# Two layers with 16 adapters on one core: order of the first block's operations, of fetches, of ScalarE's work and of layer 0's groups; six adapters prepared ahead of the tiles; the last tile stored from SyncE

## Chip, core and metric

The kernel runs on one core of a Trainium2 chip. The metric is the device time of one execution in microseconds (us), the median of several. All times within an execution are counted from the first instruction of its trace. TensorE (PE), VectorE (DVE), ScalarE (ACT), GpSimd (POOL) and SyncE (SP) run side by side, each in its own program order, and wait for one another on semaphores.

## What is computed

The input x is 64 sequences of 32 rows of 512 values (f32). Layer 0 adds x times an effective 512 x 512 weight, which is the weight plus a low-rank term, quantized to a codebook of 64 values, group by group. Layer 1 adds, for each sequence, its product with one of 16 adapter matrices.

```python
lora_delta = lora_B @ lora_A * (LORA_ALPHA / LORA_RANK)
cb = codebook / jnp.clip(jnp.max(jnp.abs(codebook)), 1e-08)
scale = jnp.exp(scale_log)
wg = (weight + lora_delta).reshape(O, I // GROUP, GROUP)
normalized = wg / scale
thresholds = (cb[:-1] + cb[1:]) * 0.5
idx = jnp.searchsorted(thresholds, normalized, side='left')
quantized = cb[idx]
w = jax.lax.stop_gradient(quantized - normalized) + normalized
w_q = (w * scale).reshape(O, I)
w_eff = w_q + lora_delta
return x @ w_eff.T
...
w = weight[adapter_ids]
return jnp.einsum('bsi,boi->bso', x, w)
...
x = x + _L0_cond_ref(x, L0_cond_weight, L0_cond_scale_log, condB_codebook, L0_cond_lora_A, L0_cond_lora_B)
x = x + _L1_cond_ref(x, itok_B_0_15, L1_cond_weight)
```

## The kernel before

**Data.** The 64 sequences are sorted by adapter on the chip. x arrives transposed, sequence by sequence, by gathers in that order (line 279), in four chunks of 16 sequences (c = 0 to 3), into the second halves of ring slots 4 to 7. A product in f32 is made of three products of rounded parts: high x high, low x high, high x low. The high half is a copy by ScalarE or POOL (`x_high` 499, `w0_high` 503, `w_high` 522, POOL 390), the low half a subtraction (`split_low` 269, by VectorE for weights and by POOL for x; `w0_low` 779).

**Layer 0.** The effective weight is made in four blocks m = 0 to 3 of 128 output columns, all by VectorE in turn: `normalise` (two sums, 761 and 765), eight `pick`s (741), `finish_block` (769 to 774), `w0_low`. A pick overwrites the entries of q above a step of the codebook; its mask comes from ScalarE (`masks_of`, 494), its value `val` in block 0 from a `hit` (694) that stands right ahead of it. `further_steps` is a branch taken for more than eight steps only; it uses `steps_n`, a register loaded at 698 ahead of block 0's sums. PE runs a group (m, c) as 12 matmuls (`layer0`, 879) in the order of the table `L0_ORDER`; ScalarE evicts it (`x1_out`, 512). Ahead of the first group PE runs 14 matmuls on zeros (911). Groups (m, 3) have banks of their own; groups of the chunks 0 to 2 share one bank per chunk, so each waits for the eviction of the group ahead in that bank.

**Layer 1.** Sequences of one adapter are taken four at a time as a tile; here they give 23 tiles, for the adapters 0 to 15: 1, 1, 1, 2, 1, 1, 1, 3, 3, 1, 2, 1, 2, 1, 1, 1. An adapter's weights are loaded (`load_w`, 1 MB, 472), an identity matrix is added (`eye`, 265, the residual), then ScalarE's high half and VectorE's low half follow. The ring has eight slots; slots 4 to 7 hold x's chunks first, so `load_w(4)` to `load_w(7)` stand behind the evictions of (3, 0) to (3, 3) in `last_of_chunk`. VectorE splits a tile's rows (822, 824), PE multiplies (929, 12 matmuls), ScalarE copies the result (528, 529), POOL stores it with an indirect copy (433).

**Order in the tile stage.** VectorE makes `w_low(0)` to `w_low(3)`, then for each adapter a the splits of its tiles, `eye(EYE_AFTER[a])` and `w_low(LOW_AFTER[a])`; ScalarE does the same with results, `load_w(a + 8)` and `w_high(EYE_AFTER[a])`. Before, EYE_AFTER[a] is a + 4 from a = 0, LOW_AFTER[a] is a + 1 from a = 3. At each adapter VectorE loads two registers (829, 830) for the loop's bounds.

**SP's queue.** codebook, ids, scale and w0 of block 0, then of block 1 (294, 298), then the gathers of chunk 0, half of chunk 1 (the other half on ScalarE's queue, between block 0's masks), chunks 2 and 3. POOL fetches blocks 2 and 3 after block 0's q is set.

Of the kernel before, what the change touches and what calls it, by code (L numbers as in the profile page):

```python
# [7 lines left out]
BF16 = mybir.dt.bfloat16  # L8
# [7 lines left out]
P = 128  # L16
B = 64
# [21 lines left out]
WARM = 14  # L39
# [11 lines left out]
L0_ORDER = (("all", 0, 0), ("all", 0, 1), ("all", 1, 0), ("all", 1, 1), ("all", 0, 2), ("all", 1, 2),  # L51
            ("all", 2, 0), ("all", 2, 1), ("all", 2, 2), ("all", 0, 3), ("all", 1, 3), ("all", 2, 3),
            ("all", 3, 0), ("all", 3, 1), ("all", 3, 2), ("all", 3, 3))
# [6 lines left out]
EYE_AFTER = {a: a + 4 for a in range(NA - 4)}  # L60
LOW_AFTER = {a: a + 1 for a in range(3, NA - 1)}
assert sorted(EYE_AFTER.values()) == sorted(LOW_AFTER.values()) == list(range(FIRST, NA))


def adapter_mlp(nc, x, codebook, ids, w0, scales, lora_a, lora_bt, w1, out):
    ctx = ExitStack()
    with ctx:
# [29 lines left out]
        zeros = sb("zeros", [P, D], BF16)  # L97
# [41 lines left out]
        end_i = sb("end_i", [1, NA], I32)  # L139
        off_i = sb("off_i", [1, NA], I32)  # L140
# [108 lines left out]
        stored = [sem(f"stored{i}") for i in range(YB)]  # L249

# [52 lines left out]
        def _(sp):  # L303
# [4 lines left out]

            sp.wait_ge(cb_in, 16)
            load_scale(sp, 1, 1, 2)  # L310
            load_w0(sp, 1, 1, 2)
# [3 lines left out]
            for c in (2, 3):  # L315
                gather(sp, c, 0, CB, order_of(sp, c, 0, CB))

        @block.gpsimd
        def _(pool):
# [80 lines left out]
            load_scale(pool, 2, 2, K)  # L400
            load_w0(pool, 2, 2, K)
# [5 lines left out]
            first_q(2)  # L407
            g.memset(x1[:, :, B * S:], 0.0)
# [17 lines left out]
            tiles_n = count_tiles(pool)  # L426
# [17 lines left out]
            later_n = pool.value_load(tiles_i[0:1, 1:2], min_val=B // TB - 2, max_val=MAX_TILES - 2)  # L444
# [7 lines left out]
            for h in range(YB):  # L452
                pool.wait_ge(stored[h], (tiles_n + (YB - 1 - h)) // YB * 16)
                pool.sem_inc(y_taken, 1)

        @block.scalar
        def _(act):
# [91 lines left out]
            activation(tiles_i[:, 1:2], end_row_ps[:, NA - 1:NA], ACT.Copy, bias=-2.0)  # L549
# [3 lines left out]
            activation(pos[:, :], pos_ps, ACT.Identity, bias=rank[:, 0:1]).then_inc(pos_ready, 1)  # L553
            act.wait_ge(steps_ready, 1)
# [4 lines left out]
            delta_out(0)  # L559
            scales_out(1, 1, 2)  # L560
            delta_out(1)
            x_high(0)
            w0_high(0)
            masks_of(1, 0, 2)
            delta_out(2)
            masks_of(1, 2, 4)
            delta_out(3)
            masks_of(1, 4, 6)
            scales_out(2, 2, K)
            masks_of(1, 6, KEEP)  # L570
# [69 lines left out]
        def _(dve):  # L640
# [167 lines left out]
            for a in range(FIRST):  # L808
                w_low(a)
# [160 lines left out]
```

## Time and profile before

| | before |
| --- | --- |
| median of 3 executions | 159.39 us (159.22 to 160.15) |
| the profiled execution | 160.04 us, span 158.3 us |
| TensorE busy | 131.4 us (83%) |
| VectorE busy | 118.8 us (75%) |
| ScalarE busy | 89.2 us (56%) |
| POOL busy | 76.9 us (49%) |
| chain that ended last | PE 63%, DVE 16%, ACT 7%, issue 6%, DMA 3% |
| mean granted clock | 0.947 of full speed |

The span runs from the first to the last instruction of the trace, and 1.7 us of the execution lie around it. A row of the timeline is: start in us, duration in us, engine, line, operation, output <- input, count; in brackets how long the engine stood idle ahead of it and what ended that. "issue" is time for which the trace shows nothing that was waited for. An engine with a small q behind its name is that engine's instruction queue.

### The profile page before, as it was taken

To read this page: it belongs to the slowest core of one execution; us is meant where nothing else is said; L and a number is where in the kernel's file an instruction comes from. 1 tells how busy PE (TensorE), PEld (TensorE's weight loads), DVE (VectorE), ACT (ScalarE), POOL (GpSimd) and SP (SyncE) were. 2 spreads that over 40 slices of the span, in tenths; PEclk is the share of its full clock that TensorE was granted. 3 is DMA by queue.
4 is the path that set the end of the run, shared out by engine and by line. 5 is a ranking of instruction groups with operands and counts; after the bars stand their busy time and mean duration, and the time that the engine had idled before them with its cause. 6 is when DMAs were issued, how large, how long until landed. Compare 5 with 4: busy or idle time off the path is not lost.

```text
span 158.3 us, 2851 instructions
## 1 busy us (share of the span) xinstructions
PE 131.4 (83%) x540; PEld 102.4 (65%) x541; DVE 118.8 (75%) x186; ACT 89.2 (56%) x142; POOL 76.9 (49%) x72
## 2 busy tenths in 40 slices
PE   0199991972899889999999999977999999999910
PEld 0099621750677567778778888755888888788600
DVE  1578989959666889799625589998989989899200
ACT  2246952992784279697131784986236394943110
POOL 7629218992099990000000337745247635579630
PEclk9999997599569999999999999999999999999996
DMA  0957983469839300000299999799738220301211
GB/s 9 244 170 183 336 203 90 126 213 293 266 101 356 151 0 0 0 4 0 48 383 377 385 397 359 232 361 405 260 120 312 102 83 35 133 17 66 83 50 50
DMA packets 14700, 27.71 MB, mean 175 GB/s; under 512 B 2528, under 2 KB 10720, under 8 KB 12640
## 3 DMA queue, kind: packets, MB, share of 16 engines
q10 hardware_dynamic: 3696, 17.57, 30.2%
q1 hardware_dynamic: 8864, 4.77, 10.9%
q0 software_dynamic: 2128, 5.25, 9.3%
q8 instruction: 3, 0.05, 0.1%
q14 instruction: 9, 0.07, 0.1%
HBM read 23.38 MB, written 6.03 MB: 186 GB/s over the span
## 4 chain that ended last, share of the span: by engine, by line
PE 63%; DVE 16%; ACT 7%; issue 6%; DMA 3%; ACTq 1%; POOL 1%; DVEq 0%; SPq 0%; POOLq 0%
PE ps L929 40%; PE ps L879 17%; DVE q L741 5%; PE ps_n L879 4%; ACT x L494 3%; DMA ids_row<-ids 3%; PE ps_w L879 2%; DVE q L769 1%; ACT w_sb L529 1%; DVE upper L682 1%; ACT raw L478 1%; DVE more_hit L694 1%; ACT raw L485 1%; POOL result L433 1%; ACTq L279 1%
## 5 line engine op out<-in xcount | busy, mean ns | idle before, releaser
L929 PE MATMUL ps<-pairs,tile_parts 128*128 x276 | 64.0, 391 | 2.4 <-ACT w_sb L529 1.9
L433 POOL DMA_INDIRECT result<-w_sb,row_now x23 | 37.2, 1615 | 57.2 <-ACT w_sb L529 48.2
L929 PEld LDWEIGHTS ps<-pairs,tile_parts 128*128 128x128 f32 x276 | 51.4, 188 | 14.9 <-issue 4.3
L879 PE MATMUL ps<-pairs,tile_parts 128*128 128x512 f32 x156 | 43.5, 440 | 9.6 <-ACT tile_parts L503 7.9
L879 PEld LDWEIGHTS ps<-pairs,tile_parts 128*128 128x128 f32 x156 | 32.5, 212 | 20.5 <-ACT tile_parts L503 9.2
L269 DVE TENSOR_TENSOR pairs<-raw,pairs 128x2048 fp32r<-128x2048 f32 x16 | 36.3, 2284 | 0.0
L522 ACT ACTIVATE pairs<-raw 128x2048 fp32r<-128x2048 f32 x16 | 30.7, 1916 | 0.0
L741 DVE COPY_PREDICATED q<-x,ps_v 128x512 f32<-128x512 uint16 x32 | 23.7, 742 | 7.1 <-ACT x L494 6.2
L269 POOL TENSOR_TENSOR pairs<-raw,pairs 128x2048 fp32r<-128x2048 f32 x4 | 18.3, 4570 | 11.3 <-ACT pairs L499 11.1
L528 ACT ACTIVATE row_now<-row_i x23 | 4.6, 202 | 27.7 <-PE ps L929 25.4
L824 DVE TENSOR_TENSOR tile_parts<-x,tile_parts x23 | 15.9, 693 | 4.1 <-DVE tile_parts L822 3.3
L822 DVE CAST tile_parts<-x x23 | 9.7, 423 | 5.7 <-issue 3.0
L529 ACT ACTIVATE w_sb<-ps x23 | 13.8, 599 | 0.2 <-issue 0.2
L512 ACT ACTIVATE x<-ps 128x512 f32<-128x512 f32 x13 | 7.9, 606 | 10.6 <-PE ps L879 10.6
L494 ACT ACTIVATE x<-ps_n,neg_steps 128x512 bf16<-128x512 f32 x16 | 10.1, 699 | 1.6 <-DVE ps_n L765 1.6
L265 DVE TENSOR_TENSOR raw<-raw,ident 128x512 f32<-128x512 f32 x12 | 8.2, 685 | 2.7 <-DMA raw<-w_t 2.7
L494 ACT ACTIVATE x<-ps,neg_steps 128x512 bf16<-128x512 f32 x8 | 5.1, 684 | 1.9 <-DVE ps L765 1.8
L879 PE MATMUL ps_n<-pairs,tile_parts 128*128 128x512 f32 x24 | 6.0, 400 | 0.0
L887 PE MATMUL ps_v<-at_slot,i_less 64*1 64x64 f32 x2 | 0.4, 284 | 6.4 <-DVE at_slot L667 6.4
L494 ACT ACTIVATE x<-ps_w,neg_steps 128x512 bf16<-128x512 f32 x8 | 5.2, 715 | 0.8 <-DVE ps_w L765 0.8
L879 PEld LDWEIGHTS ps_n<-pairs,tile_parts 128*128 128x128 f32 x24 | 4.5, 188 | 1.2
L911 PE MATMUL ps<-zeros 128*128 128x512 bf16 x14 | 5.0, 532 | 0.1
(141 smaller groups left out, 100.8 us busy)
## 6 DMA issues: line engine op xcount, KB each, us to landing
raw<-w_t ACTq DMA_DIRECT2D x16, 1024.0 KB, 5.0
raw<-x_t SPq DMA_DIRECT2D x56, 64.0 KB, 2.8
raw<-scales SPq DMA_DIRECT2D x2, 256.0 KB, 5.0
w_sb<-w SPq DMA_DIRECT2D x2, 256.0 KB, 5.4
raw<-scales POOLq DMA_DIRECT2D x1, 512.0 KB, 5.7
w_sb<-w POOLq DMA_DIRECT2D x1, 512.0 KB, 6.8
raw<-x_t ACTq DMA_DIRECT2D x8, 64.0 KB, 4.9
result<-w_sb,row_now POOLq DMA_INDIRECT x23, 4.3
```

The costliest lines, as they stand in the source:

```text
L265: return engine.tensor_tensor(d, d, eye, ALU.add)
L269: return engine.tensor_tensor(lo, landing(s), hi.bitcast(F32), ALU.subtract)
L433: g.indirect_dma_start(rows, bass.IndirectOffsetOnAxis(row_now[:, h:h + 1], 0), y[:, h, :], None, bounds_check=B * S - 1, oob_is_err=False ...
L494: activation(masks[:, n % MASKS, :], norms[m], ACT.Relu, bias=neg_steps[:, r:r + 1]).then_inc(mask_ready, 1)
L512: activation(x1[:, m, c * D:(c + 1) * D], bank(m, c), ACT.Copy).then_inc(x1_ready, 1)
L522: activation(ring_slot(a)[0], landing(a), ACT.Copy).then_inc(w_hi_ready, 1)
L529: activation(y[:, at, :], ps_y[:, at, :], ACT.Copy).then_inc(y_ready, 1)
L741: v.copy_predicated(q[:, m, :], masks[:, n % MASKS, :].bitcast(U16), val[:, r:r + 1].broadcast_to([P, D])).then_inc(picked, 1)
L822: v.tensor_copy(hi, rows).then_inc(tile_hi_ready, 1)
L824: v.tensor_tensor(lo, rows, hi.bitcast(F32), ALU.subtract).then_inc(tile_ready, 1)
L879: last = mm(bank(m, c), w[:, m, k * P:(k + 1) * P], cols[:, :, k, :], start=(n == 0 and k == 0), stop=(n == 2 and k == K - 1))
L929: last = mm(ps_y[:, h, :], xs[:, h, k * P:(k + 1) * P], pairs[:, bass.ds(at + (low + k * D), D)], start=(n == 0 and k == 0), stop=(n == 2 ...
```

## The change

- **Hits ahead of picks.** The seven values of block 0 are made in one go by a new function `values`, behind `normalise(0)`, together with the register load of `steps_n`.
- **Late fetches.** Block 1's scale and w0 move from SP to POOL (where those of 2 and 3 were), blocks 2 and 3 go behind `first_q(2)`.
- **ScalarE reordered.** `delta_out(0)` ahead of the masks of block 0; `x_high(0)` and both next deltas ahead of block 1's exponentials and masks; `x_high(2)` ahead of `w0_high(1)`; `w_high(1)` ahead of eviction (2, 2).
- **Block 3 ahead of chunk 3** in `L0_ORDER`: (3,0), (3,1), (3,2) come ahead of (1,3) and (2,3).
- **Six adapters made.** VectorE makes adapters 4 and 5 whole between the split of tile 1 and that of tile 2; `split_end_i` keeps tile 1 from being split again.
- **SyncE stores the last tile** with four conditional copies of 32 rows, POOL the others.
- **No zeros**: the 14 matmuls on zeros and their tile go.

```diff
-L0_ORDER = (("all", 0, 0), ("all", 0, 1), ("all", 1, 0), ("all", 1, 1), ("all", 0, 2), ("all", 1, 2),
-            ("all", 2, 0), ("all", 2, 1), ("all", 2, 2), ("all", 0, 3), ("all", 1, 3), ("all", 2, 3),
-            ("all", 3, 0), ("all", 3, 1), ("all", 3, 2), ("all", 3, 3))
+L0_ORDER = (("all", 0, 0), ("all", 0, 1), ("all", 1, 0), ("all", 1, 1), ("all", 0, 2), ("all", 1, 2), ("all", 2, 0),
+            ("all", 2, 1), ("all", 2, 2), ("all", 0, 3), ("all", 3, 0), ("all", 3, 1), ("all", 3, 2), ("all", 1, 3),
+            ("all", 2, 3), ("all", 3, 3))
...
-EYE_AFTER = {a: a + 4 for a in range(NA - 4)}
-LOW_AFTER = {a: a + 1 for a in range(3, NA - 1)}
+EYE_AFTER = {0: 6, 3: 7, **{a: a + 4 for a in range(4, NA - 4)}}
+LOW_AFTER = {3: 6, 6: 7, **{a: a + 1 for a in range(7, NA - 1)}}
...
-            sp.wait_ge(cb_in, 16)
-            load_scale(sp, 1, 1, 2)
-            load_w0(sp, 1, 1, 2)
             sp.wait_ge(order_ready, 1)
...
+            sp.wait_ge(row_ready, 1)
+            tiles_n = count_tiles(sp)
+            firsts = [sp.value_load(row_i[S * j:S * j + 1, bass.ds(tiles_n - 1, 1)], min_val=0, max_val=B * S)
+                      for j in range(TB)]
+            at = bass.ds((tiles_n + (YB - 1)) % YB, 1)
+            sp.wait_ge(y_ready, tiles_n + YB)
+            for j, first in enumerate(firsts):
...
+                sp.dma_start(out.rearrange("b s n -> (b s) n")[bass.ds(to, S)], y[S * j:S * j + S, at, :].rearrange(
+                    "p o n -> p (o n)"), cond=first < B * S).then_inc(last_stored, 16)
+            sp.wait_ge(last_stored, 16 * TB)
...
             first_q(0)
-            load_scale(pool, 2, 2, K)
-            load_w0(pool, 2, 2, K)
+            load_scale(pool, 1, 1, 2)
+            load_w0(pool, 1, 1, 2)
...
             first_q(2)
+
+            load_scale(pool, 2, 2, K)
+            load_w0(pool, 2, 2, K)
...
+            delta_out(0)
             act.wait_ge(steps_ready, 1)
...
-            delta_out(0)
+            x_high(0)
+            delta_out(1)
             scales_out(1, 1, 2)
-            delta_out(1)
-            x_high(0)
             w0_high(0)
-            masks_of(1, 0, 2)
             delta_out(2)
-            masks_of(1, 2, 4)
             delta_out(3)
-            masks_of(1, 4, 6)
+            masks_of(1, 0, 4)
             scales_out(2, 2, K)
-            masks_of(1, 6, KEEP)
+            masks_of(1, 4, KEEP)
...
-            rows_done(3)
+            rows_done(1)
+            w_high(3)
             last_of_chunk(1)
             last_of_chunk(2)
+            w_high(4)
+            x1_out(1, 3)
+            rows_done(1)
+            w_high(5)
+            x1_out(2, 3)
+            rows_done(1)
             last_of_chunk(3)
...
+            def values():
+                steps_n = dve.value_load(n_steps_i[0:1, 0:1], min_val=0, max_val=NC)
+                dve.wait_ge(order_ready, 1)
+                for r in reversed(range(KEEP - 1)):
+                    hit(r, val[:, r + 1:r + 2])
+                v.tensor_copy(val[:, 0:1], cb[:, NC - 1:NC]).then_inc(val_ready, 1)
+                dve.wait_ge(val_ready, 1)
+                return steps_n
...
             normalise(0)
+            steps_n = values()
...
+            dve.wait_ge(eye_ready, FIRST)
+            for a in range(FIRST):
+                w_low(a)
+            split_rows(1, slice(0, 1), slice(0, TOK))
+            dve.wait_ge(ends_ready, 1)
+            link(v.tensor_scalar(split_end_i[:, :], end_i[:, :], 2.0, None, ALU.max))
+            for a in range(FIRST, MADE):
+                eye(a)
+                w_low(a)
+            begin = 2
...
-            pe.wait_ge(picked, 4)
-            for n in range(WARM):
-                mm(ps0[:, 0, :], zeros[:, 0:P], zeros[:, :], start=True, stop=True)
```

VectorE's program at the turn to the tile stage, before: w0_low(3), the four low halves of adapters 0 to 3 (pairs<-raw,pairs), the loads of the loop's bounds, the split of tile 1 (tile_parts), the identity of adapter 4 (raw<-raw,ident).

```order
L779 TENSOR_TENSOR tile_parts<-ps_n,tile_parts 128x512
L269 TENSOR_TENSOR pairs<-raw,pairs 128x2048 x4
L829 TENSOR_LOAD end_i
...
L830 TENSOR_LOAD off_i
...
L822 COPY tile_parts<-x 128x512
...
L824 TENSOR_TENSOR tile_parts<-x,tile_parts 128x512
...
L265 TENSOR_TENSOR raw<-raw,ident 128x4x128
L829 TENSOR_LOAD end_i
```

The same place after:

```order
L790 TENSOR_TENSOR tile_parts<-ps_n,tile_parts 128x512
L271 TENSOR_TENSOR pairs<-raw,pairs 128x2048 x4
L826 CAST tile_parts<-x 128x512
L828 TENSOR_TENSOR tile_parts<-x,tile_parts 128x512
L842 TENSOR_SCALAR split_end_i<-end_i 1x16
L267 TENSOR_TENSOR raw<-raw,ident 128x4x128
L271 TENSOR_TENSOR pairs<-raw,pairs 128x2048
L267 TENSOR_TENSOR raw<-raw,ident 128x4x128
L271 TENSOR_TENSOR pairs<-raw,pairs 128x2048
L848 TENSOR_LOAD split_end_i
```

Two identities and two low halves, of the adapters 4 and 5, now stand between the split of tile 1 and the register loads that lead to tile 2; the identity of adapter 6 follows those loads.

ScalarE's program in the same part, before: evictions (x<-ps), high halves of adapters (pairs<-raw), loads of weights (raw<-w_t).

```order
L522 ACTIVATE pairs<-raw 128x2048
L512 ACTIVATE x<-ps_w 128x512
L522 ACTIVATE pairs<-raw 128x2048
L512 ACTIVATE x<-ps_n 128x512
L512 ACTIVATE x<-ps 128x512
L472 DMA raw<-w_t 128x2048
L512 ACTIVATE x<-ps 128x512
L472 DMA raw<-w_t 128x2048
L512 ACTIVATE x<-ps 128x512
L472 DMA raw<-w_t 128x2048
L512 ACTIVATE x<-ps_n 128x512
L472 DMA raw<-w_t 128x2048
```

The same part after:

```order
L526 ACTIVATE x<-ps 128x512
L486 DMA raw<-w_t 128x2048
L536 ACTIVATE pairs<-raw 128x2048
L526 ACTIVATE x<-ps 128x512
L486 DMA raw<-w_t 128x2048
L526 ACTIVATE x<-ps 128x512
L486 DMA raw<-w_t 128x2048
L536 ACTIVATE pairs<-raw 128x2048
L526 ACTIVATE x<-ps_w 128x512
L536 ACTIVATE pairs<-raw 128x2048
L526 ACTIVATE x<-ps_n 128x512 x2
L486 DMA raw<-w_t 128x2048
```

The evictions of (1,3) (ps_w) and (2,3) (the first of the two of ps_n) now stand behind three loads, and the high halves of adapters 4 and 5 stand between the evictions.

## Rows read from the trace of the kernel before

**Rows 1.** Chain that ended last: start us, us, engine, output, line, count

```profile
57.13 10.68 PE ps L879 x44
...
84.85 16.32 PE ps L929 x72
...
109.32 38.47 PE ps L929 x168
...
148.12 3.04 PE ps L929 x12
...
151.52 0.61 ACT w_sb L529
```

**Rows 2.** Timeline, VectorE in the tile stage

```profile
105.45 2.29 DVE L269 TENSOR_TENSOR pairs<-raw,pairs 128x2048 fp32r<-128x2048 f32 x1
107.65 0.42 DVE L822 CAST tile_parts<-x  x1
108.22 0.69 DVE L824 TENSOR_TENSOR tile_parts<-x,tile_parts  x1 [0.16 <-DVE tile_parts L822]
```

**Rows 3.** Timeline, VectorE from the first adapter's low half to tile 3

```profile
67.96 8.88 DVE L269 TENSOR_TENSOR pairs<-raw,pairs 128x2048 fp32r<-128x2048 f32 x4
77.98 0.43 DVE L822 CAST tile_parts<-x  x1 [1.14 <-ACTq L615]
...
81.93 0.69 DVE L265 TENSOR_TENSOR raw<-raw,ident 128x512 f32<-128x512 f32 x1 [2.68 <-DMA raw<-w_t]
...
84.49 0.69 DVE L824 TENSOR_TENSOR tile_parts<-x,tile_parts  x1 [0.16 <-DVE tile_parts L822]
...
86.68 0.43 DVE L822 CAST tile_parts<-x  x1 [0.89 <-ACTq L615]
```

**Rows 4.** Timeline, VectorE in block 0, and the picks of block 3

```profile
11.59 0.70 DVE L761 SCALAR_TENSOR_TENSOR ps<-ps_w,w_sb 128x512 f32<-128x512 f32 x1 [0.69 <-issue]
...
13.13 0.45 DVE L694 SCALAR_TENSOR_TENSOR more_hit<-key,steps,cb 128x64 f32<-128x64 f32 x1
...
17.23 0.28 DVE L694 SCALAR_TENSOR_TENSOR more_hit<-key,steps,cb 128x64 f32<-128x64 f32 x1
...
23.48 0.69 DVE L769 TENSOR_TENSOR q<-q,ps 128x512 f32<-128x512 f32 x1 [0.27 <-DVE q L741]
...
57.34 6.21 DVE L741 COPY_PREDICATED q<-x,ps_v 128x512 f32<-128x512 uint16 x8 [0.26 <-ACT x L494]
```

**Rows 5.** Timeline, block 1: VectorE's picks and ScalarE's high half

```profile
34.92 1.52 DVE L741 COPY_PREDICATED q<-x,ps_v 128x512 f32<-128x512 uint16 x2 [1.50 <-ACT x L494]
...
39.61 0.60 ACT L503 ACTIVATE tile_parts<-ps_w 128x512 fp32r<-128x512 f32 x1 [2.31 <-DVE ps_w L774]
```

**Rows 6.** Timeline of TensorE, then stretches: us, busy, granted clock, DMA share, GB/s

```profile
18.40 4.97 PE L911 MATMUL ps<-zeros 128*128 128x512 bf16 x14
...
27.05 7.32 PE L879 MATMUL ps<-pairs,tile_parts 128*128 128x512 f32 x20 [3.69 <-ACT tile_parts L503]
...
24.00:27.00 3.00, 0.00 (x0) 0.74 0.32 89
32.00:34.00 2.00, 2.00 (x10) 0.93 0.39 115
```

**Rows 7.** Timeline, x of chunk 0 on ScalarE, of chunk 1 on POOL

```profile
22.20 1.91 ACT L499 ACTIVATE pairs<-raw 128x2048 fp32r<-128x2048 f32 x1 [1.59 <-DMA raw<-x_t]
...
30.64 4.58 POOL L269 TENSOR_TENSOR pairs<-raw,pairs 128x2048 fp32r<-128x2048 f32 x1
```

**Rows 8.** The last store (timeline, line 433), then SP's gathers of 26 to 28 us

```profile
152.99 0.97 POOL L433 DMA_INDIRECT result<-w_sb,row_now  x1 [2.39 <-ACT w_sb L529]
...
DMA to landing us min/median/max: 2.6/2.6/2.6
...
L279 SPq DMA_DIRECT2D raw<-x_t x4: 332/333/333, 26.0 to 27.5; - x4
...
DMA to landing us min/median/max: 1.8/1.9/2.1
```

## What I expect, and why

> **What bounds the kernel now.** I read the chain that ended last first. From 57.13 us the matmuls follow one another [rows 1], through the second half of layer 0 and the 23 adapter tiles; a tile costs 38.47 / 14 = 2.75 us there. Before 57.13 TensorE mostly waits for VectorE, which prepares four weight blocks one after another. So two questions count: how much earlier does block 2 arrive, and does TensorE still have nothing to wait for after that?
>
> The second is the harder one, so I read VectorE's timeline in the tile stage next. Where each tile brings a new adapter it does a split (CAST, 0.57 later the subtraction of 0.69), an identity addition of 0.69 and a low half of 2.29 us: with small overlaps 4.0 us [rows 2, 3], against 2.75 on TensorE. The subtraction that begins at 108.22 ends at 108.91 and the tile's first matmul is at 109.32, 0.4 later: VectorE set this tile. The last tile started at 148.12, 0.4 behind the subtraction of its split in the same way [rows 1]. Between these two, 38.8 us apart, VectorE's work is the same before and after the change. **So the end is decided by when VectorE reaches the ninth split (107.65 now)**, unless TensorE is later still. VectorE's own way there, from the first low half at 67.96, is 39.7 us [rows 2, 3].
>
> **The front.** Block 0: the sum starts at 11.59 after 0.69 us of issue, which is the register load of n_steps; the load now stands behind both sums and runs while they do: about -0.6. The seven hits stand between the picks: from the first hit at 13.13 to the first finishing operation at 23.48 are 10.4 us. Eight picks without hits take 6.21 us (block 3), 0.78 each. Afterwards: the rest of the load 0.15, seven hits at 0.37 (an estimate between the 0.28 and the 0.45 that hits show [rows 4], their length varies) 2.6, copy and wait 0.25, picks 6.2, branch 0.25: 9.45, so -0.9. Sum of block 0: **-1.5**, bounds -1.2 and -1.8.
>
> Block 1: the picks stand 1.50 us for masks, because ScalarE puts two exponentials of 1024 columns and two deltas between them [rows 5]. The deltas now come first and four masks are made before the exponentials, which take about 1.0 us each (half of the 1.91 of 2048 columns [rows 7]). A mask of 512 columns comes every 0.6 or so by the same pass. The fifth mask is there 4 x 0.6 + 1.9 + 0.7 = 5.0 after block 1's sums, four picks are done 0.85 + 4 x 0.78 = 4.0 after them: the wait shrinks to some 1.0. Gain 0.4 to 0.5, so block 1 comes **2.0** earlier. ScalarE's row at 39.61 waited for VectorE only [rows 5], and this stays so: the new x_high(2) (1.9 us) ends near 37.1, w0_high(1) is due at 37.6.
>
> Block 2: the picks are held by masks that stand behind the evictions of groups (1,0) and (1,1), so by TensorE's pace from block 1 on. Same matmuls, same order: the 2.0 is passed on, no more. PE's continuous stretch begins at 55.1.
>
> The 14 warm-up matmuls and the zeros go at **no cost**: they end at 23.37, the granted clock averages 0.74 over 24 to 27, so it fell from 1.0 to 0.5 near 25.4, before the first real matmul at 27.05, which ran at half clock until about 32.3 [rows 6]. They bought nothing that their absence can take.
>
> The fetches: scale and w0 of block 1 leave SP's queue (two issues ahead of the gathers, idle anyway until the order is known) and go to POOL's; blocks 2 and 3 come two copies later. Block 1's are needed near 21 us, with 6 to 7 us to land from 12. Cost 0 while chunk 0 of x does not come later than now (rival three).
>
> **Block 3 ahead of chunk 3.** Same 192 matmuls. Block 3's high half was ready at 67.3 (its low half is done where the first adapter's begins, 67.96), TensorE asks for it 44 matmuls (10.68 us [rows 1]) after 55.1, at 65.8; w0_high(3) is then done at 65.3, its low half at 66.0 with four matmuls of cover. No wait, no gain. What does move are the loads behind evictions (3,0) to (3,2): 24 matmuls (5.7 us) and the 2.0 earlier. Adapter 4 landed at 81.9, where VectorE had waited 2.68 us for it, and now lands near 74.2; the 1.14 us for the first rows go too [rows 3].
>
> **Six adapters made first.** This is where I expect the gain to be given back. VectorE: four low halves from 65.96 (8.88 us for four), split of tile 1 (1.27), a small minimum (0.1 to 0.2): identity(4) at 76.2. Then strictly in turn: identity 0.69, ScalarE's w_high(4) 1.92 (as x_high, same shape [rows 7]), 0.1 of semaphores, low(4) at 78.9, identity(5) 2.2 later at 81.1, w_high(5), low(5) at 83.85, identity(6) 86.1, split of tile 2 from 86.7 to 88.0, matmul 0.4 later at **88.4**. TensorE has done tile 1 by 84.85 - 2.0 + 2.75 = 85.6 [rows 1]. It stands 2.8 us where it stood not at all.
>
> Then single splits. Between two adapters VectorE reads two registers: from subtraction to next CAST 86.68 - 84.49 = 2.2 us with no low half to hide it [rows 3]; with the CAST's 0.58 a period of 2.8. Because low halves 4 and 5 are gone from here, more of these periods lie open. From 86.7: tile 3 at 89.5, tile 4 at 92.3, tile 5 at 94.3 (same adapter), identity(7) and low(6) behind it, tile 6 at 98.4, tile 7 at 101.2, tile 8 at 104.0, and with low(7) 4.0 later tile 9 at **108.0**. The run-ahead of its queue may save 0.2. So 107.8 against 107.65: VectorE's 2.0 us head start is spent, on two waits of 2.0 for ScalarE's high halves and on register reads. TensorE alone would be there at 88.4 + 7 x 2.75 = 107.7, with VectorE's split ready at 109.5: VectorE decides. Term: **+0.2**, bounds -1.0 and +1.2.
>
> **The last tile's store.** Now: copied at 152.1 [rows 1], POOL issues at 152.99, lands 2.6 later, 155.6; the span ends at 158.3 [rows 8]. Afterwards SP issues four stores. Its gathers are 0.5 apart (four from 26.0 to 27.5) and land in 1.8 to 2.1 [rows 8]: the last issued at 153.7, landed at 155.6. Same time. Of the 2.7 us behind the landing some is POOL's own closing, which is then done earlier: -0.3, bounds -1.2 (all that POOL's 0.9 and a few waits could be) and +0.8 (conditional stores at 0.75 apart).
>
> The Trainium skill (DMA: Bandwidth & Descriptors, Latency and other measured facts) puts the first byte of SP's hardware path at 0.6 us and of POOL's software path at about 1. By it alone the store would land 0.4 earlier. The rows say otherwise for four issues in a row: 1.5 us of issue eat what the shorter path saves. By the page the sum would be 0.4 lower.
>
> **Sum.** Tile stage +0.2, store -0.3: -0.1 us. The profiled span of 158.3 belongs to an execution of 160.04, the median is 159.39; I apply the difference to the median: **159.3**.
>
> **Rivals.**
> 1. The front's gain is kept. If VectorE's queue reads its registers during the waits for ScalarE and the open periods are nearer 2.2 than 2.8 us (four of them: 2.4 us), the ninth split is early and TensorE alone sets the pace: 88.4, then 21 tiles of 2.75 to the last at 146.2 instead of 148.12, -1.9; with the store -0.3: 157.2. It decides in full once the ninth split comes by 106.0. For it: the register reads disappear behind every 2.29 us low half (105.45 to 107.65 [rows 2]). Against: the row at 86.68 shows them open behind an identity addition, and the change has less to hide them. Chance 0.27.
> 2. Clock. TensorE's new stand of 2.8 us at tile 2 is longer than the 2.1 us after which the clock fell at 25.4 [rows 6]. Half clock from there for some 5.3 us (27.05 to 32.3) costs 2.6: tile 9 then at 110.3 by TensorE, 1.0 later than now, and the last at 110.3 + 14 x 2.75 = 148.8, 0.7 later than now; with the store -0.3: 159.8. It decides once TensorE loses over 1.8 us. It stays within 1% by itself. Chance 0.20.
> 3. Slower: x of chunk 0. ScalarE now takes x_high(0) ahead of delta_out(1) and block 1's exponentials. From x_high(0) (22.20, waited for the gather) to the end of POOL's low half of chunk 1 are 13.0 us [rows 7], then 1.3 of matmuls, an eviction, a load and x_high(2), all ahead of w0_high(1): 17.2 us. Due at 37.6, so it decides if the gather lands after 20.4. With less ahead of it I expect 19; if it lands at 22.2 as now, the front's gain goes and the tile stage's loss stays: +1.8 to +2.0, 161.2. Chance 0.15.
> 4. The forecast itself, within 1%: 0.38.
>
> A change of 1% (1.6 us) is about what a measurement of this kernel can tell. Faster by more 0.27 (rival one), slower 0.18 (rival three, and 0.03 of rival two with a slow store), within 0.55 (the rest). The range is 157.0 (rival one with the store's lower bound cut short) to 161.2 (rival three). The likeliest case's own range is 158.2 to 160.5.
>
> **What would show it.** Block 0's first finishing operation at 22.0, w0_high(1) at 37.6, the long stretch of matmuls from 55.1. The identity addition of adapter 4 near 76.2 and two VectorE waits of 2 us for ScalarE. The second tile's matmuls at 88.4, behind a wait of 2.8. The ninth split at 107.8. The last store landed 3.5 us after the copy. I am wrong if the ninth split comes before 106.5, if the gather of chunk 0 lands after 20.4, or if the last tile's matmuls do not start 0.4 us behind VectorE's subtraction.

## The result, and the profile after

| | before | after |
| --- | --- | --- |
| median of 20 executions | 159.25 us (158.04 to 160.15) | 161.04 us (160.09 to 162.81) |
| ratio | | 1.0113 [1.0088, 1.0138] |
| profiled execution, its span | 160.04, 158.3 us | 161.43, 159.7 us |

The kernel is 1.1% slower, 1.8 us; I had forecast no change, 159.3. The page of the kernel after, its first part (share of the span in brackets), the engines' shares of the chain that ended last, and two rows of the costliest groups:

```profile
PE 127.1 (80%) x526; PEld 102.0 (64%) x527; DVE 119.5 (75%) x186; ACT 88.5 (55%) x142; POOL 72.6 (45%) x73
...
PE 45%; DVE 13%; ACT 12%; DMA 8%; POOL 7%; issue 6%; SPq 5%; DVEq 1%; ACTq 0%
...
L944 PE MATMUL ps<-pairs,tile_parts 128*128 x276 | 65.7, 401 | 3.1 <-DVE tile_parts L828 3.1
...
L513 ACT ACTIVATE pairs<-raw 128x2048 fp32r<-128x2048 f32 x2 | 3.8, 1906 | 7.4 <-DMA raw<-x_t 7.4
```

TensorE held 63% of the chain before and holds 45% now. The two waits in the last rows lead to the two places where the change loses: ScalarE stands 7.4 us for the gather of x, and TensorE 3.1 us in the tile stage. The chain that ended last, of after, shows both in order of time (start us, us, what):

```profile
15.94 8.30 DMA raw<-x_t
...
24.26 1.92 ACT pairs L513
...
26.25 4.56 POOL pairs L271
...
30.80 1.85 POOL pairs L402
...
32.72 4.58 POOL pairs L271
...
37.34 1.23 PE ps L898 x4
...
38.59 0.35 ACT x L526
...
39.08 1.20 ACT pairs L513
...
40.88 0.60 ACT tile_parts L517
...
79.50 1.93 ACT pairs L536
81.44 2.29 DVE pairs L271
...
91.43 62.86 PE ps L944 x264
```

**Front.** ScalarE takes `x_high(0)` at 24.26, 2.1 us later than before [rows 7]. From there on it is a chain: POOL's low half of chunk 0, its cast, its low half of chunk 1, TensorE's last matmuls of (0, 1), the eviction, `x_high(2)`, and only then `w0_high(1)` at 40.88, where before had 39.61 [rows 5] and I had forecast 37.6. The gather landed at 24.24; the prediction had called itself wrong if that came after 20.4. **Tile stage.** The strict turn of two identities, high halves and low halves is there, and the second tile starts at 91.43.

The timeline of after (start us, duration us, engine, line, operation; in brackets the idle time and what ended it), to be read against [rows 4], [rows 3, 2], [rows 6] and [rows 8]:

```profile
12.33 0.46 DVE L708 SCALAR_TENSOR_TENSOR more_hit<-key,steps,cb 128x64 f32<-128x64 f32 x1 [0.28 <-issue]
...
13.28 2.10 DVE L708 SCALAR_TENSOR_TENSOR more_hit<-key,steps,cb 128x64 f32<-128x64 f32 x1
...
22.61 0.69 DVE L780 TENSOR_TENSOR q<-q,ps 128x512 f32<-128x512 f32 x1 [0.26 <-DVE q L752]
...
28.23 6.82 PE L898 MATMUL ps<-pairs,tile_parts 128*128 128x512 f32 x20 [10.22 <-ACT tile_parts L517]
...
68.71 8.89 DVE L271 TENSOR_TENSOR pairs<-raw,pairs 128x2048 fp32r<-128x2048 f32 x4
...
81.44 2.29 DVE L271 TENSOR_TENSOR pairs<-raw,pairs 128x2048 fp32r<-128x2048 f32 x1 [1.98 <-ACT pairs L536]
...
86.32 2.29 DVE L271 TENSOR_TENSOR pairs<-raw,pairs 128x2048 fp32r<-128x2048 f32 x1 [1.98 <-ACT pairs L536]
...
89.77 0.43 DVE L826 CAST tile_parts<-x  x1 [0.56 <-issue]
...
92.49 0.43 DVE L826 CAST tile_parts<-x  x1 [1.44 <-issue]
...
95.88 0.43 DVE L826 CAST tile_parts<-x  x1 [2.11 <-issue]
...
111.10 0.42 DVE L826 CAST tile_parts<-x  x1
...
155.78 2.78 SPq L325 DMA_DIRECT2D result<-w_sb  x4
```

Block 0's first finishing operation comes at 22.61 (before 23.48, forecast 22.0). The first low half of the tile stage comes at 68.71 (before 67.96, forecast 65.96) and the ninth split at 111.10 (before 107.65, forecast 107.8). From the first low half to the ninth split are 42.4 us (before 39.7, forecast 41.8).

### The profile page after: what moved, and what is told of

Read it like the earlier page. It is cut to its first block, busy times and chain, and to the rows that moved or that the text cites. A ratio compares the mean times of both kernels' runs of the same rounds, so it can differ in the third digit from the quotient of the medians.

```text
span 159.7 us, 2846 instructions
## 1 busy us (share of the span) xinstructions
PE 127.1 (80%) x526; PEld 102.0 (64%) x527; DVE 119.5 (75%) x186; ACT 88.5 (55%) x142; POOL 72.6 (45%) x73
## 4 chain that ended last, share of the span: by engine, by line
PE 45%; DVE 13%; ACT 12%; DMA 8%; POOL 7%; issue 6%; SPq 5%; DVEq 1%; ACTq 0%
PE ps L944 39%; DVE pairs L271 7%; PE ps L898 6%; POOL pairs L271 6%; DMA raw<-x_t 5%; ACT pairs L536 5%; SPq L281 4%; ACT x L508 3%; DMA ids_row<-ids 3%; ACT pairs L513 2%; ACT x L526 1%; POOL pairs L402 1%; DVE raw L267 1%; DVE q L752 1%; SPq L274 1%
## 5 line engine op out<-in xcount | busy, mean ns | idle before, releaser
L944 PE MATMUL ps<-pairs,tile_parts 128*128 x276 | 65.7, 401 | 3.1 <-DVE tile_parts L828 3.1
L944 PEld LDWEIGHTS ps<-pairs,tile_parts 128*128 128x128 f32 x276 | 53.6, 195 | 15.1 <-issue 3.7
L447 POOL DMA_INDIRECT result<-w_sb,row_now x22 | 31.7, 1442 | 65.5 <-issue 40.4
L898 PE MATMUL ps<-pairs,tile_parts 128*128 128x512 f32 x156 | 42.3, 432 | 16.8 <-ACT tile_parts L517 13.6
L898 PEld LDWEIGHTS ps<-pairs,tile_parts 128*128 128x128 f32 x156 | 31.7, 207 | 27.0 <-ACT tile_parts L517 14.6
L536 ACT ACTIVATE pairs<-raw 128x2048 fp32r<-128x2048 f32 x16 | 30.5, 1914 | 4.9 <-DVE raw L267 4.3
L752 DVE COPY_PREDICATED q<-x,ps_v 128x512 f32<-128x512 uint16 x32 | 23.7, 740 | 6.9 <-ACT x L508 6.1
L828 DVE TENSOR_TENSOR tile_parts<-x,tile_parts (+1 forms) x23 | 15.9, 693 | 3.4 <-DVE tile_parts L826 2.5
L826 DVE CAST tile_parts<-x (+1 forms) x23 | 9.7, 424 | 6.8 <-issue 6.0
L513 ACT ACTIVATE pairs<-raw 128x2048 fp32r<-128x2048 f32 x2 | 3.8, 1906 | 7.4 <-DMA raw<-x_t 7.4
L267 POOL TENSOR_TENSOR raw<-raw,ident 128x512 f32<-128x512 f32 x4 | 5.0, 1274 | 0.0
```

The costliest lines, as they stand in the source:

```text
L267: return engine.tensor_tensor(d, d, eye, ALU.add)
L447: g.indirect_dma_start(rows, bass.IndirectOffsetOnAxis(row_now[:, h:h + 1], 0), y[:, h, :], None, bounds_check=B * S - 1, oob_is_err=False ...
L536: activation(ring_slot(a)[0], landing(a), ACT.Copy).then_inc(w_hi_ready, 1)
L752: v.copy_predicated(q[:, m, :], masks[:, n % MASKS, :].bitcast(U16), val[:, r:r + 1].broadcast_to([P, D])).then_inc(picked, 1)
L826: v.tensor_copy(hi, rows).then_inc(tile_hi_ready, 1)
L828: v.tensor_tensor(lo, rows, hi.bitcast(F32), ALU.subtract).then_inc(tile_ready, 1)
```

## The experiments

Each ratio is to the kernel before, with its 95% interval. "After" or "before" in an edit is the kernel that it starts from.

### Taking the change apart

**a_fetch, a_fetch2** (the same kernel twice): after, with SP and POOL fetching as before. **b_fetch**: before, with the late fetches alone.

```diff
+            sp.wait_ge(cb_in, 16)
+            load_scale(sp, 1, 1, 2)
+            load_w0(sp, 1, 1, 2)
...
-            load_scale(pool, 1, 1, 2)
-            load_w0(pool, 1, 1, 2)
```

> The changed kernel with the fetches put back: block 1's scale and w0 on SP ahead of the gathers, blocks 2 and 3 on POOL behind first_q(0). Theory: the megabyte that POOL now asks for at 14.9 and 15.5 us runs against the last gathers of chunk 0 (they take 7 to 8 us to land against 5), so x_high(0) begins at 24.3 and everything behind it is late. Then x_high(0) begins near 22.0 here, POOL's low half of chunk 1 ends near 35 (37.3 in the changed kernel), group (1,0) starts near 40.0 (41.5), and the time falls by 1 to 2 us against the changed kernel's 161.0, to a ratio of 1.000 to 1.005 with before. Rival, ScalarE's order alone: x_high(0) comes early, but the time stays at a ratio of 1.011. Rival, the fetches don't matter: x_high(0) stays near 24.

> The kernel of run a_fetch once more. Theory: the fetches' old order costs as much as the late one on average, x_high(0) varies between 22.2 and 24 from one execution to the next: ratio 1.009 to 1.012 with a spread of 2 us. Rival: run a_fetch's median was high by chance, ratio 1.000 to 1.005.

> The kernel before with the late fetches alone. Theory: the megabyte now meets the last gathers of chunk 0, x_high(0) comes at 23.5 to 24.3 instead of 22.2, group (0,0) and block 1 follow by 1 to 1.5 us, as ScalarE has x_high(0) between delta_out(1) and w0_high(0): ratio 1.004 to 1.010. Rival: the old order meets as much traffic on average, no change: 0.998 to 1.002.

Measured 1.0107 [1.0073, 1.0142], 1.0117 [1.0074, 1.0159] and 0.9985 [0.9949, 1.0022]: the late fetches are worth nothing, either way. The profiled execution of a_fetch had looked fast (span 157.1), because it was the fastest of its kernel; executions of one kernel lie some 2 us apart here, and the second series of the same kernel gave the same ratio. In the two profiled executions `x_high(0)` does start at 22.22 and 22.92, 1.3 to 2.0 us earlier than in after, as the theory for a_fetch had it, and b_fetch has it at 24.68, and yet the medians stay. What takes these 1.3 to 2.0 us up is open.

**a_made4**: after, with adapters 4 and 5 back in the loop (tile 1 is still split ahead of it).

```diff
-MADE = 6
+MADE = 4
-EYE_AFTER = {0: 6, 3: 7, **{a: a + 4 for a in range(4, NA - 4)}}
-LOW_AFTER = {3: 6, 6: 7, **{a: a + 1 for a in range(7, NA - 1)}}
+EYE_AFTER = {a: a + 4 for a in range(NA - 4)}
+LOW_AFTER = {a: a + 1 for a in range(3, NA - 1)}
...
-            w_high(4)
...
-            w_high(5)
```

> The changed kernel with adapters 4 and 5 made in the loop again (identity additions and low halves behind the adapters they stood behind before, w_high(4) and w_high(5) out of layer 0's end). Theory: TensorE's stand of 3.1 us at tile 2 and the half clock that follows it (90.5 to 97.1 us) go; VectorE then sets two or three tiles later on, as it did. Expected 2.5 to 3.2 us less than the changed kernel, 157.9 to 158.5, ratio 0.990 to 0.996. Rival, the stand only moves: VectorE makes adapters 4 and 5 between tiles 3 and 6 and the same 3 us come there: ratio 1.008 to 1.012.

0.9819 [0.9784, 0.9853], 156.25 us: against after's 1.0113, **the six adapters cost 2.9%, 4.7 us**. Its timeline, VectorE (its low halves start at 68.6, as after's do):

```profile
80.15 0.69 DVE L267 TENSOR_TENSOR raw<-raw,ident 128x512 f32<-128x512 f32 x1 [1.54 <-issue]
82.11 0.43 DVE L824 CAST tile_parts<-x  x1 [1.27 <-issue]
...
105.89 0.41 DVE L824 CAST tile_parts<-x  x1
```

The split of the second tile is 7.7 us earlier than after's 89.77. By the ninth split 5.2 us are left of this: 37.3 us from the first low half, where after takes 42.4.

**m_order**: a_made4 with the old `L0_ORDER` and ScalarE's lines for it.

```diff
-L0_ORDER = (("all", 0, 0), ("all", 0, 1), ("all", 1, 0), ("all", 1, 1), ("all", 0, 2), ("all", 1, 2), ("all", 2, 0),
-            ("all", 2, 1), ("all", 2, 2), ("all", 0, 3), ("all", 3, 0), ("all", 3, 1), ("all", 3, 2), ("all", 1, 3),
-            ("all", 2, 3), ("all", 3, 3))
+L0_ORDER = (("all", 0, 0), ("all", 0, 1), ("all", 1, 0), ("all", 1, 1), ("all", 0, 2), ("all", 1, 2),
+            ("all", 2, 0), ("all", 2, 1), ("all", 2, 2), ("all", 0, 3), ("all", 1, 3), ("all", 2, 3),
+            ("all", 3, 0), ("all", 3, 1), ("all", 3, 2), ("all", 3, 3))
...
```

> The kernel of run a_made4 with the table of groups as it was: (1,3) and (2,3) ahead of block 3. Theory: the new order gives nothing on TensorE, but brings the loads of adapters 4 to 7 5.7 us forward; without it VectorE waits again 2 to 3 us for adapter 4 and the first rows, its ninth split comes 1.5 to 2 us later, and the time rises by 1.5 to 2.2 us: ratio 0.991 to 0.996. Rival: VectorE's wait is taken up by slack and nothing changes, ratio 0.980 to 0.984.

0.9977 [0.9953, 1.0001], 158.62 us. So block 3 ahead of chunk 3 gives 1.6%, 2.5 us. Timeline of m_order:

```profile
82.13 0.69 DVE L267 TENSOR_TENSOR raw<-raw,ident 128x512 f32<-128x512 f32 x1 [3.38 <-DMA raw<-w_t]
```

Here VectorE waits 3.38 us for adapter 4's load and adds its identity at 82.13, about where before did [rows 3]; in a_made4 it adds it at 80.15 and the load has landed by then. From the first low half to the ninth split it takes 39.7 us, not 37.3: the gain is the earlier load, as argued, and it is measured with adapters 4 and 5 in the loop only.

**a_warm**: after, with the 14 matmuls on zeros.

```diff
+            pe.wait_ge(picked, 4)
+            for n in range(WARM):
+                mm(ps0[:, 0, :], zeros[:, 0:P], zeros[:, :], start=True, stop=True)
```

> The changed kernel with the 14 matmuls on zeros put back. Theory: they end at least 5 us ahead of the first group, the clock has fallen again by then, so no difference: ratio 1.009 to 1.013. Rival, without them the first groups run longer at half clock: here 1 to 2.5 us less than the changed kernel, ratio 0.996 to 1.005.

1.0143 [1.0107, 1.0178]: no difference from after. The clock has to be read from the matmuls here. First TensorE's timeline of after, then stretches of it (us, busy time and matmuls, granted clock, DMA share, GB/s):

```profile
28.23 4.21 PE L898 MATMUL ps<-pairs,tile_parts 128*128 128x512 f32 x9 [10.22 <-ACT tile_parts L517]
31.38 3.67 PE L898 MATMUL ps<-pairs,tile_parts 128*128 128x512 f32 x13
...
30.00:32.00 2.00, 2.00 (x6) 1.00 0.42 115
...
90.00:91.00 1.00, 0.00 (x0) 0.68 1.07 451
91.00:92.00 1.00, 0.57 (x1) 0.50 1.09 442
...
97.00:98.00 1.00, 1.00 (x5) 0.91 0.00 0
```

Stretches of a_warm:

```profile
24.00:27.00 3.00, 0.32 (x2) 0.90 0.55 145
...
30.00:32.00 2.00, 2.00 (x6) 0.50 0.46 126
```

In after the stretches say 1.00 up to 32 us, but the trace holds no record of the clock ahead of 32.3, and where it holds none the profile shows full speed. The matmuls tell otherwise: the first nine of after take 4.21 us, 0.47 each, the thirteen from 31.38 on take 3.67, 0.28 each. From 30 to 32 us both kernels run six matmuls, although one shows 1.00 and the other 0.50. So the first group runs at half clock with the zeros and without them, and the clock rises at 32.3 in after, at 33.2 in a_warm. The zeros only bring it up for a while ahead of the gap, and it has fallen again (0.90 over 24 to 27 us, half from then on) when the real work begins. (Means over such a stretch, like the 0.947 of the kernel before, are somewhat too high for the same reason.)

**b_store**: before, with the last tile's store on SP alone (as in the change). **b_hits**: before, with the hits ahead of the picks alone. **b_sh**: both. Of the edit, the part of b_hits (that of the store stands under "The change"):

```diff
-            def value(i):
...
+            def values():
+                steps_n = dve.value_load(n_steps_i[0:1, 0:1], min_val=0, max_val=NC)
+                dve.wait_ge(order_ready, 1)
+                for r in reversed(range(KEEP - 1)):
+                    hit(r, val[:, r + 1:r + 2])
```

> The kernel before with one part of the change, the last tile stored by SP. In the changed kernel the span ends 4.45 us after the last copy out of PSUM, before 6.2. Theory: the store's change alone gives this: ratio 0.987 to 0.991, about 1.7 us less, with SP's four issues taking 2.8 us. Rival, my forecast's term: 0.3 us less, ratio 0.997 to 1.000, and the 1.7 us came from something else at the end.

> The kernel before with one part of the change, the seven hits and the register load behind normalise(0). Theory: block 0's finish comes 0.9 to 2 us earlier than 23.5, and as block 1 waits for VectorE there (x of chunk 0 lands at 22.2 and is early enough), 1.0 to 2.0 us reach the ninth split and the end: ratio 0.988 to 0.994. Rival: POOL's copies into q hold one hit for 2 us as in the changed kernel, or ScalarE's delta_out(1) holds normalise(1), and under 0.6 us are left: ratio 0.996 to 1.000.

> The kernel before with the hits ahead and the store by SP, nothing else. Theory: the two add, -0.6 and -1.2 us: ratio 0.987 to 0.991. Rival: the hits' gain in run b_hits was chance, ratio 0.992 to 0.994.

0.9925 [0.9899, 0.9951], 0.9961 [0.9939, 0.9984] and 0.9846 [0.981, 0.9883]: -1.2, -0.6 and together -2.5 us. Timeline of b_store:

```profile
151.63 0.60 ACT L543 ACTIVATE w_sb<-ps  x1
153.08 2.45 SPq L328 DMA_DIRECT2D result<-w_sb  x4
```

From the end of the copy (152.23) to the end of the span (156.6) are 4.4 us, in after 4.45, in before 6.2 [rows 1, 8].

### ScalarE's order

**m_xhigh**: a_made4 with `x_high(0)` behind `delta_out(1)` and `scales_out(1, 1, 2)`. **a_xh2**: after, with `x_high(2)` behind `w0_high(1)` and one mask. **late_xh2**: m_late (below) with the same.

```diff
-            x_high(2)
             w0_high(1)
-            masks_of(2, 0, 4)
+            masks_of(2, 0, 1)
+            x_high(2)
+            masks_of(2, 1, 4)
```

> The kernel of run a_made4 with x_high(0) behind delta_out(1) and block 1's exponentials, as these stood before. Theory: the chain through x of chunk 0 sets block 1, so taking the deltas out of x_high(0)'s way starts the first group up to 1 us earlier but moves (1,0) by less than 0.4: ratio 0.979 to 0.983. Rival, ScalarE's order is the fault: normalise(1) comes 1.3 us earlier and the whole 1.3 us reach the end, ratio 0.973 to 0.976.

> The changed kernel with x_high(2) behind w0_high(1) and one mask again, as before. Theory: in the changed kernel w0_high(1) at 40.88 waited behind x_high(2) (39.08 to 40.98), itself behind eviction (0,1) of 38.59; VectorE's block 1 was done at 40.2. Without it w0_high(1) begins at 40.2, 0.6 us earlier, and the time falls by 0.3 to 0.7: ratio 1.006 to 1.010. Rival: the low half of chunk 2 on POOL then comes too late for (0,2), and nothing is gained: 1.011.

> Run m_late with x_high(2) behind w0_high(1) and one mask. There w0_high(1) at 38.76 waited for VectorE only, x_high(2) was over at 37.7. Theory: nothing to gain, POOL's low half of chunk 2 starts 3 us later, within its slack: ratio 0.969 to 0.973. Rival: masks 2 to 4 of block 2 come 1.9 us later behind x_high(2) and VectorE's block 2 with them: 0.974 to 0.980.

0.985 [0.9809, 0.9892], 1.0113 [1.0081, 1.0145], 0.9698 [0.9665, 0.9731]: each as its starting kernel. Neither move alone is the cause. In the profile of a_xh2 `w0_high(1)` does come 1.3 us earlier than in after, at 39.58, and the median stays all the same.

**m_act**: m_order with the whole of ScalarE's old order; what is left of the change is hits, late fetches, no zeros and the store.

```diff
+            delta_out(0)
+            scales_out(1, 1, 2)
+            delta_out(1)
             x_high(0)
-            delta_out(1)
-            scales_out(1, 1, 2)
             w0_high(0)
+            masks_of(1, 0, 2)
             delta_out(2)
+            masks_of(1, 2, 4)
             delta_out(3)
-            masks_of(1, 0, 4)
...
+            w0_high(1)
+            masks_of(2, 0, 1)
             x_high(2)
-            w0_high(1)
```

> The kernel of run m_order (old table, four adapters, ratio 0.998) with ScalarE's program up to the last block's evictions as it was before the change. What is left of the change: hits, late fetches, no zeros, the store. Theory: ScalarE's new order costs the front 1 to 1.5 us: ratio 0.988 to 0.992 here. Rival: it costs nothing, the front's loss is spread or chance: 0.996 to 0.999.

0.9872 [0.9839, 0.9906] against m_order's 0.9977: **ScalarE's new order costs 1.05%, 1.7 us.** What VectorE does in block 1 differs so; timeline of m_order:

```profile
26.69 0.70 DVE L768 SCALAR_TENSOR_TENSOR ps_w<-ps_n,w_sb 128x512 f32<-128x512 f32 x1 [1.18 <-ACT raw L499]
27.62 0.70 DVE L772 TENSOR_TENSOR ps_w<-ps_w,raw 128x512 f32<-128x512 f32 x1 [0.23 <-ACT raw L492]
...
29.75 3.09 DVE L748 COPY_PREDICATED q<-x,ps_v 128x512 f32<-128x512 uint16 x4 [0.77 <-ACT x L508]
33.92 3.08 DVE L748 COPY_PREDICATED q<-x,ps_v 128x512 f32<-128x512 uint16 x4 [1.08 <-ACT x L508]
37.25 0.69 DVE L776 TENSOR_TENSOR q<-q,ps_w 128x512 f32<-128x512 f32 x1 [0.24 <-DVE q L748]
```

and of m_act:

```profile
25.08 0.69 DVE L771 SCALAR_TENSOR_TENSOR ps_w<-ps_n,w_sb 128x512 f32<-128x512 f32 x1
...
27.43 4.78 DVE L751 COPY_PREDICATED q<-x,ps_v 128x512 f32<-128x512 uint16 x6 [0.18 <-ACT x L508]
33.73 1.51 DVE L751 COPY_PREDICATED q<-x,ps_v 128x512 f32<-128x512 uint16 x2 [1.52 <-ACT x L508]
35.48 0.69 DVE L779 TENSOR_TENSOR q<-q,ps_w 128x512 f32<-128x512 f32 x1 [0.24 <-DVE q L751]
```

With `delta_out(1)` behind `x_high(0)`, which waits for the gather, block 1's sum waits too (1.18 and 0.23), and the first masks, now behind two deltas, come 0.77 late. The picks' own wait shrinks from 1.52 to 1.08, as I had figured, but block 1 is finished 1.8 later. m_xhigh takes the waits of the sums away and finishes block 1 at 35.60; there `x_high(2)`, ahead of `w0_high(1)` and behind the serial chain of x, still starts at 38.87. So two things stand in the way at once, and either alone undone leaves the other. That pairing is my reading of the two traces; no run has only these two moves undone.

### The gather of chunk 0

**m_late**: a_made4, with POOL's fetch of blocks 2 and 3 only when chunk 0 of x has landed. **a_late**: the same on after.

```diff
-            load_scale(pool, 2, 2, K)
-            load_w0(pool, 2, 2, K)
...
+            pool.wait_ge(x_in[0], 16 * CB)
+            load_scale(pool, 2, 2, K)
+            load_w0(pool, 2, 2, K)
```

> The kernel of run a_made4 (ratio 0.982, chunk 0's x_high at 23.4 us) with the fetch of blocks 2 and 3 moved once more: POOL asks for it only when chunk 0's gathers have landed, behind first_q(3). Theory: the megabyte is what delays these gathers, and the chain gather, x_high(0), POOL's two low halves, group (0,1), eviction, x_high(2), w0_high(1) sets block 1. Then x_high(0) begins at 19 to 20.5, w0_high(1) at 37.6 to 38.5 (40.0), and the time falls by 1 to 2.5 us to a ratio of 0.966 to 0.976. Rival, SP's issue pace and not the megabyte: x_high(0) stays at 22 or later, ratio 0.98. Second rival, the fetch now comes too late for block 1's exponentials of blocks 2 and 3 (needed near 31 us): these wait, ratio 0.98 or above.

> The changed kernel, all parts kept (six adapters too), with only the fetch of blocks 2 and 3 put off until chunk 0's gathers have landed. Theory: as in run m_late, x_high(0) begins near 20.4 and w0_high(1) 1 to 2 us earlier; TensorE sets the pace from tile 2 on, so the gain reaches the end: 1 to 2.5 us under the changed kernel, ratio 0.996 to 1.005. Rival: with six adapters made first the front doesn't count, ratio 1.011.

0.9709 [0.9676, 0.9741] and 1.0013 [0.9984, 1.0042]: 1.1 and 1.0% better than a_made4 and after, 1.6 to 2 us. Timeline of m_late:

```profile
20.42 1.91 ACT L513 ACTIVATE pairs<-raw 128x2048 fp32r<-128x2048 f32 x1 [3.33 <-DMA raw<-x_t]
...
38.76 0.60 ACT L517 ACTIVATE tile_parts<-ps_w 128x512 fp32r<-128x512 f32 x1 [1.06 <-DVE ps_w L783]
```

How long SP's gathers of 15 to 16 us take to land shows why, in us: first after, then m_late.

```profile
DMA to landing us min/median/max: 5.3/6.8/8.3
```

```profile
DMA to landing us min/median/max: 3.9/4.0/4.2
```

Late means behind other transfers, not issued late. `x_high(0)` comes 3.0 us earlier than in a_made4 (23.41), and `w0_high(1)` waits for VectorE again, as before.

**m_q**: a_made4 with POOL's copies of q for blocks 1 and 2 behind the fetches, the clearing of x1's pad and `delta_one(0)`. **best1**: m_late with these copies behind the clearing and `delta_one(0)` (the fetches of blocks 2 and 3 stay behind them). The edit of m_q:

```diff
-            first_q(1)
-            first_q(2)
...
+            first_q(1)
+            first_q(2)
```

> The kernel of run a_made4 with POOL's two copies into q for blocks 1 and 2 (13.7 to 14.9 us, two of 0.6 us) put behind the fetches and the clearing of x1's pad. In the changed kernel one hit of VectorE takes 2.10 us instead of 0.28, from 13.28, while these copies run. Theory: VectorE's operation with two inputs waits for them; here the seven hits take 2.0 to 2.8 us together (4.0), block 0's first finishing operation comes at 21.0 to 21.7 (22.6), but the time hardly falls (chunk 0's x sets block 1): ratio 0.979 to 0.983. Rival: the long hit is due to something else (ScalarE's reads of PSUM, DMA traffic), and stays at 2 us.

> Run m_late with POOL's copies into q for blocks 1 and 2 moved behind the clearing of x1's pad and delta_one(0), as in run m_q. Theory: with chunk 0's x at 20.4 the 2 us that VectorE wins on the hits are used at last for group (0,0), but block 1 still hangs on x: 0 to 0.8 us under m_late, ratio 0.966 to 0.971. Rival: the chain through x is no longer the longest and 1.5 to 2 us come out, ratio 0.958 to 0.963.

0.9839 [0.9802, 0.9875] and 0.9707 [0.9679, 0.9736]: no gain in time. But m_q shows the hold. Timeline of m_q:

```profile
12.44 0.28 DVE L706 SCALAR_TENSOR_TENSOR more_hit<-key,steps,cb 128x64 f32<-128x64 f32 x1 [0.27 <-issue]
...
20.48 0.69 DVE L778 TENSOR_TENSOR q<-q,ps 128x512 f32<-128x512 f32 x1 [0.26 <-DVE q L750]
```

and of best1, where POOL's copies fall beside the hits again:

```profile
13.81 0.94 POOL L418 MEMSET x<- 128x1024 f32 x1
...
14.09 2.29 DVE L706 SCALAR_TENSOR_TENSOR more_hit<-key,steps,cb 128x64 f32<-128x64 f32 x1
...
15.13 1.16 POOL L397 COPY q<-step_cb 128x512 f32<-128x512 f32 x2
```

In m_q block 0 is finished 2.1 us earlier than in a_made4, yet `x_high(0)` stays at 23.7, and the chain behind x decides.

**best2**: best1 with both identities added first and the two low halves put behind tiles 2 and 3.

```diff
-MADE = 4
-EYE_AFTER = {a: a + 4 for a in range(NA - 4)}
-LOW_AFTER = {a: a + 1 for a in range(3, NA - 1)}
+MADE = 6
+EYE_AFTER = {0: 6, 3: 7, **{a: a + 4 for a in range(4, NA - 4)}}
+LOW_AFTER = {1: 4, 2: 5, 3: 6, 6: 7, **{a: a + 1 for a in range(7, NA - 1)}}
...
                 eye(a)
-                w_low(a)
```

> Run best1 with the identities of adapters 4 and 5 ahead of tile 2, as in the change, but their low halves behind the splits of tiles 2 and 3, where VectorE otherwise waits 1.3 us each for its register reads. Theory: the loss of six adapters lies in the two round trips through ScalarE, not in the early work; without these trips the low halves fill the open periods, the ninth split comes 1 to 2 us earlier than in best1 and TensorE is never kept waiting at tile 2: 0.5 to 1.5 us under best1. Rival: the early work itself delays tile 2, and best2 is 1 us or more over best1.

0.9788 [0.9757, 0.9819], 1.2 us worse than best1. Even without the waits for ScalarE, adding the identities ahead only delays the splits (the second tile's comes at 83.22, in best1 at 80.31): ahead of it VectorE stands 1.52 and 1.76 us for the loads of adapters 5 and 6, which have not landed yet. The best versions are m_late, late_xh2 and best1, alike within their intervals: **3% faster than before, 4% faster than after.**

## Why the prediction failed

The kernels before, b_store, b_sh, m_act, m_order, a_made4 and after form a ladder, each with one part more than the one ahead of it. In us: store -1.2, hits -1.3 (-0.6 where they were added alone, in b_hits), late fetches and no zeros +0.4, which the intervals do not tell from nothing, ScalarE's order +1.7, block 3 ahead -2.5, six adapters +4.7. They sum to the measured +1.8 because each is a difference between neighbours; another order of adding may give other sizes. The intervals of the ratios (about 0.3% either way) leave each term open by some 0.5 us and more.

1. **The front, "Sum of block 0: -1.5" and "Gain 0.4 to 0.5, so block 1 comes 2.0 earlier": the step that failed.** Block 0 gained 0.87 in the profile, not 1.5: from the first hit to the first pick are 4.0 us (12.33 to 16.32) where I had 2.85, because one hit was held for 2.10; in m_q without the hold it is 1.7 (12.44 to 14.18). Block 1 came 1.3 later instead of 2.0 earlier, the first low half of the tile stage 0.75 later. I had costed the move of `x_high(0)` at nothing for as long as the gather landed by 20.4, and took 19 for it, because less stood ahead of it; it landed at 24.24. m_late and a_late show that the landing time depends on what else is being transferred, and that this costs 1.6 to 2 us: 4.0 us without the fetch of blocks 2 and 3 beside it, up to 8.3 with it. m_act shows that ScalarE's new order as a whole, which puts block 1's work behind that gather, costs 1.7. This was rival three, with a chance of 0.15. It names the chain rightly (`x_high(0)`, POOL's low halves, eviction, `x_high(2)`, `w0_high(1)`), and it lacked one branch, the sum of block 1 behind `delta_out(1)`. That its 161.2 lies so near the measured 161.04 is in part luck: the ninth split came 1.2 us later than it would have had it (3.45 behind before, against 2.2), and the store's gain, which it took as 0.3, was 1.2 or more.

2. **Block 3 ahead of chunk 3 and the six adapters, "term +0.2".** The term was a head start of 2.0 less 2.1 to 2.2 of longer way for VectorE. The way came out near: from the first low half to the ninth split 42.4 us (forecast 41.8, before 39.7), with two VectorE waits of 1.98 (forecast 2.0), the second tile 22.7 after the first low half (22.4), and register reads open at 0.56, 1.44 and 2.11. The term did not: the ninth split came 3.45 later than before, not 0.2, since the head start was missing and 0.75 was lost. And the small net figure held two large ones that I had never costed one without the other; m_order and a_made4 do: -2.5 and +4.7.

3. **Rival two happened as well**, in the profile of after: TensorE stood 3.13 us at the second tile and its clock fell to half near 90.4, until about 97.2. The 22 tiles from 91.43 take 62.86 us, 2.4 more than 22 times 2.75, and TensorE never waits again, so it and not VectorE set the ninth tile there (113.3). Little of it reaches the end, since VectorE would have held the ninth tile until about 112.8 and the last until 151.3, and the last began at 151.4.

4. **The zeros, cost 0: right, and for the reason given.** The first group ran at half clock before the change with the zeros ahead of it [rows 6], and it does so in after without them: 0.47 us for each of its first nine matmuls, after 10.22 us of idling, and 0.28 from 31.38 on. The Trainium skill (TensorE: Matmul & The Clock Gate, What's actually happening) describes the throttled state as the default, which activity releases. These rows of after agree.

5. **The store, "-0.3, bounds -1.2 and +0.8": undersized.** SP's four conditional issues take 2.45 to 2.78 us, 0.8 to 0.9 apart where I took 0.5 from the gathers, so that part of the term is worse than I said. The time behind the copy shrinks all the same, from 6.2 to 4.4 us, so what lies behind POOL's own store must be most of the 2.7 us of which I counted "some". That it is POOL's closing is argued from this and was not tried by itself. b_store gives -1.2, the bound.

My range of 157.0 to 161.2 holds the result, at its slow edge. The weight was wrong: I gave the front's transfer 0.15 although the wait for it stood in [rows 7].

## What to carry to other kernels

Cost every part of a change by itself, with the others in and out: this one holds a gain of 2.5 us and a loss of 4.7 in two edits that I had added up before weighing either. Before moving an operation ahead in an in-order queue, write down what its input waits for and everything that then stands behind it (here a delta that the next block needs), and find out which large transfer can push the landing back. Putting one megabyte behind the small gathers brought more (1.6 to 2 us) than all the reordering that was meant to use them.

## What the runs showed of the hardware that I had not expected

- A VectorE operation of 64 columns with two inputs in SBUF takes 0.28 us alone and up to 2.10 and 2.29 us while POOL copies (0.47 for one that began near the end of POOL's copies in the kernel before). POOL's clearing of memory is not shown to hold it: in m_late two hits of 0.28 run beside it, at 15.35 and 15.56. The Trainium skill (GPSIMD Engine Reference, 1. Specifications) says that POOL shares its SBUF interfaces with VectorE and that they contend where the latter reads two inputs from there. The trace agrees: 0.28 us in m_q, where POOL's copies come later, 2.10 in after.
- A granted clock of 1.00 ahead of the first record in a trace is no reading: after 10.22 us of idling the first nine matmuls of after took 0.47 us each under a shown 1.00, with six from 30 to 32 us as in a_warm under 0.50, and later ones 0.28. Fourteen matmuls on zeros, 3.8 us ahead of the work, left no gain in time.
- The landing of small gathers went from 4.0 to as much as 8.3 us with a large fetch beside them.
- Ending the kernel with a store by SP rather than POOL ends the span 4.4 us after the last copy rather than 6.2, though its four issues take longer.
